# Recurrent key dot products as group products on TensorE, with the entries carried through DRAM, and the loops written out

### Which function is being tuned?

```python
rk = jax.nn.softmax(rk, axis=-1)
def rec_step(carry, inp):
    R, h = carry
    zt, kt, vt, bt = inp
    q_rec = jax.nn.softmax(h, axis=-1)
    v_old = jnp.einsum('bhij,bhj->bhi', R, kt)
    R = R + (bt * (vt - v_old))[..., :, None] * kt[..., None, :]
    h = zt + jnp.einsum('bhij,bhj->bhi', R, q_rec)
    return ((R, h), h)
```

### What was edited?

The dots of the recurrent keys leave VectorE. The keys are stored row by row (`rk_rows`), TensorE transposes them in four fills (`rk_turned`), and forms the products of 8 tokens with each other in two units (`rgram_of`); ScalarE copies them out, in an order that lets a DMA pick the diagonal entries; SyncE stores them to DRAM and loads them back (`move_rgrams`), between the second and the third chunk of the gates of the tile before. `r_dot` multiplies what came back with the normalizers, in 7 products. In VectorE's order the keys' step and the normalization now stand before `r_dot` and no longer in the recurrence. In tile 0 the statistics are computed before the dots. The loops over the tiles and over the encoder's pairs on TensorE, VectorE, ScalarE and GpSimd are written out (shown for VectorE's tiles and GpSimd's; the others are changed in the same way). Left out below are semaphores and small constants.

```diff
@@ -86,16 +86,22 @@
+RKT = [("rkT", i) for i in range(4)]
+RGRAM = [[("rgram", 2 * u + a) for a in range(2)] for u in range(2)]
...
-    return BACK1 * back + OWN * own + KEYS1 * ahead + BACK2 * back + KEYS2 * ahead + AHEAD * ahead
+    return (BACK1 * back + OWN * own + KEYS1 * ahead + BACK2[:2] * back + RKT * own + BACK2[2:] * back + RGRAM[0] * own
+            + KEYS2[:2] * ahead + RGRAM[1] * own + KEYS2[2:] * ahead + AHEAD * ahead)
...
-        0: OWN + GRAM0 + ring_order(False, False, True), NT - 1: ring_order(True, True, False),
+        0: OWN + GRAM0 + RKT + RGRAM[0] + RGRAM[1] + ring_order(False, False, True), NT - 1: ring_order(True, True, False),
@@ -238,13 +246,15 @@
+        rraw = sb("rraw", [P, ROWS - 1, H, ROWS])
...
-        rk = sb("rk", [P, H, ROWS + 1, DH])
+        rk_rows = sb("rk", [P, ROWS + 1, H, DH])
+        rk = rk_rows[:].rearrange("p s h d -> p h s d")
@@ -294,6 +304,11 @@
+        rkT = zprod[:].rearrange("p h s d -> p (h s d)").rearrange("p (c g s n) -> p c g s n", c=2, g=GRAMS, s=ROWS)
+        rbounce = [some.rearrange("p (n j m) -> p n j m", n=GROUP, j=R_UNIT) for some in (
+            hs[:].rearrange("p s h d -> p (s h d)"), prod[:].rearrange("p h s d -> p (h s d)")[:, 0:2 * ROWS * P])]
+        rgram_rows = nc.dram_tensor("rgram_rows", (GRAMS, ROWS, HALF_GRAMS, H * ROWS), F32, kind="Internal").ap()
@@ -463,6 +482,19 @@
                     sp.dma_start(raw[:, i].rearrange("p h s -> p (h s)"), gram_rows[:, i]).then_inc(raw_loaded, 16)
+            def move_rgrams(t):
+                for u in range(R_UNITS):
+                    sp.wait_ge(rgram_copied, 2 * (t * R_UNITS + u) + 2)
+                    sp.wait_ge(ring_taken, fill(t, "rgram", 2 * u + 1) + 1)
+                    for n in range(GROUP):
+                        sp.dma_start(rgram_rows[2 * n:2 * n + 2, :, R_UNIT * u:R_UNIT * (u + 1), :].rearrange(
+                            "a s j m -> (a s) (j m)"), rbounce[u][n::GROUP, n].rearrange("p j m -> p (j m)")
+                            ).then_inc(rgram_moved, 16)
+                sp.wait_ge(rgram_moved, (t + 1) * 16 * GROUP * R_UNITS)
+                for i in range(ROWS - 1):
+                    sp.dma_start(rraw[:, i].rearrange("p h s -> p (h s)"), rgram_rows[:, i]).then_inc(rraw_loaded, 16)
@@ -472,6 +504,8 @@
                     slot = c % GB_SLOTS
+                    if c == GB_SLOTS and t < NT - 1:
+                        move_rgrams(t + 1)
...
                         sp.wait_ge(gx_ready, t * E + CHUNK * (c - GB_SLOTS + 1))
@@ -486,6 +520,7 @@
             move_grams(0)
+            move_rgrams(0)
@@ -515,7 +550,7 @@
-            with pool.Fori(1, NT - 2) as t:
+            for t in range(1, NT - 2):
@@ -653,11 +688,12 @@
+                dve.wait_ge(slow_sorted, SORTS)
...
                     src = h_all[:, at:at + n // ROWS].rearrange("p t b d -> p (t b) d")
...
-                    centred = zprod[:].rearrange("p h s d -> p (h s d)")[:, 0:n * D].rearrange("p (b d) -> p b d", d=D)
+                    centred = flat_ru[:, 0:n * D].rearrange("p (b d) -> p b d", d=D)
@@ -819,19 +855,10 @@
                 a = stage("rdots", t)
-                if not is_first(t):
-                    dve.wait_ge(ring_full, fill(t, "hsT", ROWS // 2 - 1) + 1)
+                dve.wait_ge(rraw_loaded, (t + 1) * 16 * (ROWS - 1))
...
-                    m = ROWS - 1 - i
-                    a.did(V.tensor_tensor(rprod[:, :, 0:m, :], rk[:, :, i + 2:, :],
-                                           rk[:, :, i + 1:i + 2, :].broadcast_to([P, H, m, DH]), ALU.mult))
-                    yield
-                    a.settle()
-                    a.did(V.tensor_reduce(rdots[:, :, i, i + 1:], rprod[:, :, 0:m, :], AX, ALU.add))
-                    yield
-                    a.settle()
-                a.did(V.tensor_tensor(rdots[:], rdots[:], nrb[:].unsqueeze(2).broadcast_to([P, H, ROWS, ROWS]), ALU.mult))
-                yield
+                    a.did(V.tensor_tensor(rdots[:, :, i, i + 1:], rraw[:, i, :, i + 1:], nrb[:, :, i + 1:], ALU.mult))
+                    yield
@@ -844,13 +871,13 @@
                     m = ROWS - l
-                    a.did(V.tensor_tensor(prod[:, :, 0:l, 0:m],
+                    a.did(V.tensor_tensor(wprod[:, :, 0:l, 0:m],
...
-                                          prod[:, :, 0:l, 0:m], ALU.add))
+                                          wprod[:, :, 0:l, 0:m], ALU.add))
@@ -1041,10 +1068,9 @@
                     run(rk_sum(t))
-                    run(r_dot(t))
-                    ffn_set()
                     run(token_stats("stats1", FIRST_STATS, NT))
                     run(chain(mixing, dot(t), changes))
+                    ffn_set()
@@ -1058,18 +1084,12 @@
                     run(islice(keys, 2))
-                run(chain(init(t), () if first else r_dot(t), r_delta(t)))
+                run(chain(init(t), keys, front(t + 2) if ahead else (), r_dot(t), r_delta(t)))
...
-                after = iter(front(t + 2) if ahead else ())
-                for k, _ in enumerate(halves[0]):
+                for _ in halves[0]:
...
-                    for _ in range(ELU_AT.get(k, 0)):
-                        next(keys, None)
-                    next(after, None)
                 run(halves[1])
-                run(keys)
-                run(after)
@@ -1079,7 +1099,7 @@
             iteration(1)
-            with dve.Fori(2, NT - 2) as t:
+            for t in range(2, NT - 2):
@@ -1242,6 +1262,39 @@
+            def rk_turned(t):
+                pe.wait_ge(rk_exp, t + 1)
+                for i in range(4):
+                    def write(ps):
+                        for k in range(4):
+                            mm = T_.transpose(ps[:, k * P:(k + 1) * P],
+                                              rk_rows[:, 1 + 4 * (i % 2) + k, 4 * (i // 2):4 * (i // 2) + 4, :].rearrange("p h d -> p (h d)"),
+                                              ident[:])
+                        return mm
+                    event(t, "rkT", i, write)
+            def rgram_of(t, u):
+                if u == 0:
+                    pe.wait_ge(ring_taken, fill(t, "rkT", 3) + 1)
+                wait(pe, rgram_copied, 2 * (t * R_UNITS + u))
+                for a in range(2):
+                    wait(pe, ring_taken, fill(t, "rgram", 2 * u + a) - 1)
+                banks = [h_ps[0], h_ps[1]] + [ring_ps[parity(t, "rgram", 2 * u + a)] for a in range(2)]
+                for j in range(R_UNIT):
+                    for c in range(2):
+                        at = (2 * j + c) * ROWS * GROUP
+                        for a in range(2):
+                            gg = a * HALF_GRAMS + R_UNIT * u + j
+                            for hl in range(HL):
+                                rows = slice(hl * DH, (hl + 1) * DH)
+                                some = rkT[rows, c, gg].rearrange("k s n -> k (s n)")
+                                mm = T_.matmul(banks[hl][a * D:(a + 1) * D, at:at + ROWS * GROUP], some, some,
+                                               start=True, stop=True)
+                                if (j, c, a) == (R_UNIT - 1, 1, 1):
+                                    mm.then_inc(rgram_full if hl < 2 else ring_full, 1)
@@ -1283,7 +1336,7 @@
+                rk_turned(t + 1) if t < NT - 1 else None
                 done(pe, "gates", t + 1)
                 event(t + 1, "gT", 0, lambda ps: T_.transpose(ps[:, 0:P], g[:].rearrange("p e a q -> p (e a q)"), ident[:]))
@@ -1388,6 +1441,11 @@
                         ahead(0, "gram", u)
+                    rk_turned(0)
+                    for u in range(R_UNITS):
+                        rgram_of(0, u)
+                    pe.wait_ge(rgram_copied, 2 * R_UNITS)
+                    for u in range(UNITS):
@@ -1395,8 +1453,10 @@
                     gate_logits(t - 1)
-                if not last:
-                    for p in range(2, 4):
+                for p in range(2, 4):
+                    if not first:
+                        rgram_of(t, p - 2)
+                    if not last:
...
                     experts(t - 1, 0, FFN_BEFORE)
@@ -1542,6 +1602,23 @@
+            def rk_turns_taken(t):
+                for i in range(4):
+                    c, r0 = i // 2, 4 * (i % 2)
+                    take(t, "rkT", i, lambda ps: [lambda: S.copy(
+                        rkT[:, c, :, r0:r0 + 4, :].rearrange("p g q n -> p q g n"),
+                        ps[:].rearrange("p (q n g) -> p q g n", q=4, g=GRAMS))])
+            def rgram_taken(t, u):
+                def turned(ps, hl):
+                    return (rbounce[u].rearrange("p n j (c k s) -> p k n (j c) s", c=2, k=HL)[:, hl],
+                            ps.rearrange("p (jc s n) -> p n jc s", s=ROWS, n=GROUP))
+                for hl in range(2):
+                    act.wait_ge(rgram_full, 2 * (t * R_UNITS + u) + (hl + 1))
+                    S.copy(*turned(h_ps[hl][:], hl)).then_inc(rgram_copied, 1)
+                for a in range(2):
```

(29 more changed lines are left out.)

### What did one profiled run look like?

How to read it: one execution, slowest core, us unless ns; L and a number is a source line. 1 busy time by engine, 2 the same in 40 slices (tenths; PEclk the granted TensorE clock), 3 DMA queues, 4 the chain that set the end, 5 groups by cost and what they waited for, 6 DMA issues and landing times.

```text
span 2645.6 us, 41814 instructions
## 1 busy us (share of the span) xinstructions
PE 1893.3 (72%) x13746; PEld 1154.3 (44%) x13746; DVE 2282.0 (86%) x4671; ACT 897.5 (34%) x1920; POOL 389.1 (15%) x261
## 2 busy tenths in 40 slices
PE   6864568778586858678685858678686868688665
PEld 4631443626263534536262534536263544536251
DVE  3749979999998989899899989899898989999981
ACT  2431224333333424333333334233333324342212
POOL 0000003030201103030202112030202103030303
PEclk8955778989796979888797979788796969888787
DMA  3000002020201111020201111020201112020202
GB/s 78 0 1 16 7 13 66 14 66 22 65 21 42 33 30 53 17 67 19 65 22 49 32 32 47 15 67 20 65 22 43 36 26 53 17 67 19 69 1 73
DMA packets 101071, 97.26 MB, mean 37 GB/s; under 512 B 38894, under 2 KB 67855, under 8 KB 100625
## 3 DMA queue, kind: packets, MB, share of 16 engines
q1 hardware_dynamic: 100850, 94.33, 13.7%
HBM read 80.64 MB, written 13.63 MB: 36 GB/s over the span
## 4 chain that ended last, share of the span: by engine, by line
DVE 53%; PE 21%; issue 13%; ACT 7%; DMA 2%; SPq 2%; DVEq 0%; POOL 0%; ACTq 0%; POOLq 0%
DVE hs L826 6%; DVE prod L910 6%; DVE rdots L830 5%; DVE zprod L890 4%; PE h_ps L1294 4%; DVE qd L914 4%; DVE prod L929 4%; PE ring_ps L1167 3%; DVE hs L866 2%; SPq L456 2%; PE vec_ps L1266 2%; DMA gram_rows<-exT 2%; DVE kqT L737 2%; PE ring_ps L1199 2%; PE l_pair L1339 2%
## 5 line engine op out<-in xcount | busy, mean ns | idle before, releaser
L515 POOL TENSOR_TENSOR gx<-xT,gb 128x512 f32<-128x512 f32 x256 | 388.4, 1520 | 2237.2 <-DMA gb<-g_rows 1663.3
L1294 PE MATMUL h_ps<-prod,ident 128*128 128x128 f32 x2304 | 309.0, 292 | 171.1 <-DVE prod L929 171.1
L1339 PE MATMUL l_pair<-gx,w 64*128 64x512 f32 x1024 | 320.4, 701 | 109.4 <-POOL gx L515 59.5
L1294 PEld LDWEIGHTS h_ps<-prod,ident 128*128 128x128 f32 x2304 | 284.7, 202 | 197.8 <-DVE prod L929 195.1
L1572 ACT ACTIVATE hT<-l_pair 128x1024 f32<-128x1024 f32 x256 | 263.6, 1030 | 296.6 <-PE l_pair L1339 296.6
L1294 PE MATMUL h_ps<-zprod,ident 128*128 128x128 f32 x2304 | 292.2, 281 | 6.3 <-DVE zprod L890 5.0
L1294 PEld LDWEIGHTS h_ps<-zprod,ident 128*128 128x128 f32 x2304 | 268.1, 192 | 57.9 <-issue 40.7
L1353 PE MATMUL y_ps<-hT,w 128*64 128x512 f32 x1024 | 290.8, 648 | 0.1
L910 DVE TENSOR_TENSOR prod<-rk,eh 128x384 f32<-128x384 f32 (+6 forms) x224 | 252.6, 1169 | 34.4 <-ACT eh L1621 34.4
L1167 PE MATMUL ring_ps<-slowT,oT 64*128 64x256 f32 (+1 forms) x768 | 191.5, 476 | 35.3 <-ACT v L1491 22.4
L1199 PE MATMUL ring_ps<-oT,slowT 64*128 64x512 f32 x256 | 120.8, 1035 | 132.9 <-ACT kqT L1514 111.2
(11 more groups left out here) (205 smaller groups left out, 2775.1 us busy)
## 6 DMA issues: line engine op xcount, KB each, us to landing
gb<-g_rows SPq DMA_DIRECT2D x256, 256.0 KB, 3.9
raw<-gram_rows SPq DMA_DIRECT2D x128, 64.0 KB, 2.2
gram_rows<-exT SPq DMA_DIRECT2D x496, 16.0 KB, 1.8
out_h<-h_all SPq DMA_DIRECT2D x16, 256.0 KB, 2.8
kqT<-in_dft SPq DMA_DIRECT2D x1, 1536.0 KB
w<-in_L_ffn_w SPq DMA_DIRECT2D x3, 512.0 KB
g_rows<-gT SPq DMA_DIRECT2D x16, 64.0 KB, 1.5
prod<-in_phase SPq DMA_DIRECT2D x1, 864.0 KB
```

The source lines that it names most:

```text
L515: pool.tensor_tensor(gx[e % 2][:], xT[:], gb[slot][:, e % CHUNK, :], ALU.mult).then_inc(gx_ready, 1)
L1294: mm = T_.matmul(h_ps[half][:, 0:HH * DH], ident[:], src[:, half * HH:(half + 1) * HH, j, :], start=(j == 0 and not last), stop=(j == m - ...
L1339: mm = T_.matmul(l1_ps[a], w1[rows, e, :], gx[e % 2][rows, :], start=True, stop=True)
```

### How fast was the old version?

| | |
|---|---|
| time, median of 3 runs | 2631.49 us (2630.57 to 2637.26) |
| the profiled execution's own time | 2647.43 us |
| its span | 2645.6 us |
| VectorE (DVE) busy | 2282.0 us, 86% |
| TensorE (PE) busy | 1893.3 us, 72% |
| ScalarE (ACT) busy | 897.5 us, 34% |
| GpSimd (POOL) busy | 389.1 us, 15% |
| mean granted TensorE clock | 0.832 of full speed |
| chain that ended last | DVE 53%, PE 21%, issue 13%, ACT 7%, DMA 2%, SPq 2% |

### What happened to the run time?

Slower: a run takes 1.6% more time than it did.

The changed kernel takes 2679.57 us (median, 2669.81 to 2681.94), beside 2634.14 us for the kernel before (2630.57 to 2637.26). The ratio is 1.0158, with a 95% interval of 1.0128 to 1.0188: slower by 1.6%. Forecast were 2580 us and faster.

A forecast was written before the change was run, and what follows sets the result against it. VectorE, 86% busy, was taken to bound the kernel. From 2631 us came off 15 for the tiles, 19 for tile 0 and 15 for the encoding loops: 2582, predicted as 2580 us, range 2480 to 2660.

The forecast's parts named there:

- 302 us of VectorE's work: Products and reductions of the recurrent dots leave VectorE, 19 us a tile; most of it was expected to turn into waiting.
- the dots would arrive about when the old ones ended: After stores and loads through DRAM, the entries arrive near 1449 to 1451 us in the tile shown.
- the experts would be held back: SyncE's queue holds back gate chunks 2 to 7 until the loads are issued, so experts 4 to 9 end later.
- TensorE's first sum: Start of the recurrence's sums on TensorE in the tile shown: from 1460.0 us to an estimated 1468.
- The recurrence's first maximum: At 1464.7 us in the tile shown before the change; forecast about 5 us later.
- the balance against this delay: Per tile, the later first maximum against savings in the recurrence and at the loop's return: net about -1 us, -15 in all.
- a key step and a small product: VectorE work no longer in the recurrence: a key step of 1.9 us and a small product, together 2.5 us saved.
- the return of the loop: Idle time at the return of the loop over the tiles, 3.3 us, saved over 12 tiles.
- the start: Savings in tile 0 and in the written-out encoding loops: 34 us forecast, 19 and 15.
- 19 for tile 0: Tile 0 saves its 19 us of dots, since the statistics fill its wait.
- 15 for the encoder's loops: The written-out encoding loops save perhaps 15 us.
- The way to the other side that was named: Strongest way to a slower result: the queue delays the experts by 6 us more a tile, giving about 2670 us.

### Why was the prediction wrong?

The main cause of the measured 2679.57 against 2634.14 us is that TensorE begins the recurrence's sums 9.7 us later behind the gates of the experts (46.1 against 36.4 us, medians over 15 tiles, the 36.4 with only the loops written out). VectorE, relieved of 19 us of dots a tile, waits instead. The lateness has two sources. SyncE's one queue issues the dots' 23 transfers ahead of gate chunks 2 to 7; and the two gram units stand on TensorE between the key projections, so that the first expert starts 6.0 us later. With a third gate buffer, so that the queue no longer held the experts up, the sums began 5.6 us earlier and the kernel took 2615.58 us; with the first gram unit made while TensorE waited for the gates, 3.4 us earlier and 2627.66 us; with both, 7.9 us earlier and 2574.16 us. (6.0 and 5.6 are more than 9.7, since in 9 of 15 tiles of the changed kernel TensorE's second expert already runs at full clock, granted 1.00 for 0.50, which gives 1.9 us back.) The loops are no part of the loss: written out alone they brought the kernel before to 2596.51 us, so that the rest of the change costs 83 us.

Point by point (the times of single stretches are from the profiled executions, which are 22 us apart where the medians are 45 apart):

- That 302 us of VectorE's work would go and turn into waiting held: its busy time fell from 2282.0 to 1996.1 us, and it waits 170.6 us for keys, 168.7 for TensorE and 49.6 for the dots.
- That the dots would arrive about when the old ones ended held: the step that uses them starts 27.6 us behind the gates before and 28.2 after, on the average of 15 tiles.
- That the experts would be held back held in kind. The forecast put TensorE's first sum 8 us later; it came 7.9 us later in the tile that the forecast was worked out from, and 9.7 in the median. It named the queue alone as the reason. That the gram units push the start of the experts back by 6.0 us was not counted, so the nearness of the 8 us is in part luck. The recurrence's first maximum, the first result that VectorE takes from these sums, was put 5 us later and came 6.8 us later on average (102.0 us over 15 tiles). In the last two it came 7.9 and 11.6 us later; the first of them has no normalization and the last no key step either to place in the wait. The forecast took one tile for all.
- The step that failed is the balance against this delay. The forecast set 5 us of delay against 2.5 us for a key step and a small product taken out of the recurrence and 3.3 us for the return of the loop, and made that -1 us a tile and -15 us in all. Its own terms give less, 75 - 37.5 - 39.6 = -2 us over 15 tiles and 12 returns, and the sum would have read 2595 us. Measured were +6.8, -1.0 and -3.1 us a tile, so +2.7. The -1.0 is what the stretch from the first maximum to the tail (the last normalization of an earlier tile) shrank by with the loops written out in both (933.8 to 920.2 us over 14 tiles), and the -3.1 what the loops alone took from it (43.5 us).
- Why only 1.0 of the 2.5 us came back can be read from the traces. The first product of the recurrence behind the maximum now falls together with a product of GpSimd: in 15 of 32 cases it takes 1.63 us and in the others 0.56; before the change it took 1.63 us in 1 of 32. That is 15.5 us in all (33.9 against 18.4), 1.0 us a tile. The rows are of the kernel before and of the changed one, where GpSimd's own row stands last:

```profile
1467.84 1.00 DVE L910 TENSOR_TENSOR prod<-rk,eh 128x384 f32<-128x384 f32 x2
1476.33 2.10 DVE L937 TENSOR_TENSOR prod<-rk,eh 128x384 f32<-128x384 f32 x2 [0.26 <-ACT eh L1704]
1476.36 1.65 POOL L550 TENSOR_TENSOR gx<-xT,gb 128x512 f32<-128x512 f32 x1 [1.96 <-PE l_pair L1392]
```

- The largest miss of a single term was the start: 34 us were forecast, 19 for tile 0 and 15 for the encoder's loops. The first maximum of tile 0 came 12.0 us earlier (280.2 for 292.2), and 6.3 of them were lost again by the next gates. The encoder's loops gave 4.1 us where they alone were written out (the statistics begin at 135.3 instead of 139.4). In the changed kernel they begin at 131.8, with a granted clock of 0.92 over the first 90 us against 0.87 in the other two. The second round of statistics came forward by 32.4 us. But the change also puts the first weights' step (`w`) of VectorE behind the statistics, and TensorE waits for it ahead of the key projections of the next tile, for which VectorE then waits 10.8 us (the first 5.91, the second row):

```profile
244.59 2.07 PE L1423 MATMUL h_ps<-w,gx 64*128 64x512 f32 x2 [15.99 <-DVE w L759]
256.04 1.23 DVE L773 SCALAR_TENSOR_TENSOR kqT<-exT,kqT 128x1024 f32<-128x1024 f32 x1 [5.91 <-ACT kqT L1574]
```

- The way to the other side that was named, the experts held back by 6 us more a tile, was priced at 2670 us, near the measured 2679.57. That is luck in the number: the sums came 1.7 us later than forecast, not 6, and the rest came from the terms set against them. The chances were 0.76 for faster, 0.08 for the same and 0.16 for slower; at 1.6% the result is less than 2% from the kernel before, which counts as the same.

### What carries over to other kernels?

When work is taken off the busiest engine and sent round through others and DRAM, ask what stands behind each new piece in the queues that it enters. Here the same 23 transfers and two gram units a tile took 2679.57 or 2574.16 us, by their place and one gate buffer more. Taking 302 us off VectorE gave nothing by itself; a third prefetch buffer gave back 64 us, and a piece pulled into TensorE's wait 52. Work of another stage taken out of a chain gives back only what it really lengthened it by, and what then falls together on two engines can take some of it again; measure that by a control with the same loops.

### What did the runs show of the hardware?

A loop's return costs. At each of the 11 returns of its loop over the tiles VectorE stood 3.11 to 3.29 us without a releaser, 34.7 us in all; with the loops written out the gap is 0.09 us, and seven loops so changed gave 38 us back. The Trainium skill, Runtime: NRT & Kernel Launch, section Instruction fetch mechanics, says that a taken branch to a target outside the prefetched window stalls for the fetch of its page. The gaps at the returns agree with it; no run shows the fetch itself.

A VectorE operation with two tensors can take as long as GpSimd's beside it needs. In the kernel before:

```profile
1450.02 1.58 POOL L515 TENSOR_TENSOR gx<-xT,gb 128x512 f32<-128x512 f32 x1 [1.01 <-PE l_pair L1339]
1450.64 1.02 DVE L866 TENSOR_TENSOR hs<-rdots 128x48 f32<-128x48 f32 x1 [0.18 <-DVE rdots L833]
```

In the changed kernel the same operation, with GpSimd waiting for gates, took 0.17 us:

```profile
1456.79 0.17 DVE L893 TENSOR_TENSOR hs<-rdots 128x48 f32<-128x48 f32 x1 [0.18 <-DVE rdots L860]
```

The slow one ends at 1451.66, GpSimd's at 1451.60. The Trainium skill, SBUF — State Buffer, section SBUF: two separate sides, describes a port pair that the two engines hold by turns, for a VectorE operation with two SBUF inputs beside a GpSimd operation that reads SBUF. The trace agrees; no run took it apart.
